# A state-space stretch rebuilt up to its first scan, with the second state's sums moved from GpSimd to TensorE

## What was changed

It reorders four things: the load of `w1` behind the nine reloads; the keys' and values' blocks (keys of block 1 ahead of the input projection, values of block 0 and keys of block 2 behind the skip, values of block i+1 in round i, keys three blocks ahead at the round's end); the halving of the taps ahead of the first residual; and `largest(i)` into round i. The stretch up to the first scan is worked in halves of 512 columns, the last channel tile's convolution is done by TensorE with four diagonal matrices, the table for softplus is loaded ahead by name, and the inputs of round 0 are made by VectorE from B rows that TensorE spreads in PSUM. In rounds 0 to 6 the second state's products are summed by TensorE as well (`SUMS_PE`), and GpSimd's running sum stays zero. The sum of that zero tile near the end stays in the program.

```diff
+SUMS_PE = (0, 1, 2, 3, 4, 5, 6)
...
-            sp.dma_start(w1[:, :], w1_d).then_inc(ld_w1, 16)
             sp.wait_ge(st_kv, 32)
             for j in range(WIN):
                 sp.dma_start(kvg[1 + j * GQ:1 + (j + 1) * GQ, :, :], kv_scr[:, j, :].rearrange("(g i) k -> i g k", i=GQ))\
                   .then_inc(ld_kvg, 16)
-
+            sp.dma_start(w1[:, :], w1_d).then_inc(ld_w1, 16)
...
-                if n >= 4:
+                if n >= 6:
...
-            for n in range(DS):
+            for n in range(2, DS):
                 inputs(n)
...
             root(1, 1)
+            pool.wait_ge(conv_half, 1)
+            for n in range(DC):
+                pool.tensor_scalar(diag[:, n, :], ident, conv_w[:, ET - 1, n:n + 1], None, ALU.mult).then_inc(diag_made, 1)
             scales_of(1)
...
-            input_of(0, 0)
-            input_of(0, 1)
             for i in range(NC - 1):
                 input_of(i + 1, 0)
                 if i + 2 < NC:
                     scales_of(i + 2)
                 input_of(i + 1, 1)
-                sum_of(i)
+                if i not in SUMS_PE:
+                    sum_of(i)
...
-            for m in range(CH):
-                values_of(0, m)
             key_columns(0)
...
+
+            def inner(m):
+
                 act.wait_ge(xz, m + 1)
-                if m < 2:
-
...
+                act.activation(xpad[:, 2 * m:2 * m + 2, :, DC - 1:LP], bank(m, 0, 512)
+                               .rearrange("p (t b l) -> p t b l", t=2, b=B), ACT.Copy).then_inc(xz_sb, 1)
+                for t in range(2 * m, min(2 * m + 2, ET - 1)):
+                    ins = act.activation(acc[:, t, :], bank(m, (t % 2) * T, T), ACT.Identity, bias=conv_b[:, t:t + 1],
+                                         scale=conv_w[:, t, DC - 1:DC])
+                ins.then_inc(xz_sb, 1)
+
+            def gate(m):
+
+                act.wait_ge(xz, 3 + m)
+                act.activation(zT[:, m * 512:(m + 1) * 512], bank((6, 0)[m], 0, 512), ACT.Copy).then_inc(xz_sb, 1)
+
+            inner(0)
+            inner(1)
+            link(act.activation(aneg[:, :, :], a_log, ACT.Exp))
+            act.activation(aneg[:, :, :], aneg[:, :, :], ACT.Copy, scale=-1.0).then_inc(aneg_ready, 1)
+            gate(0)
+            acc_f = acc.rearrange("p t n -> p (t n)")
+            act.wait_ge(conv, 1)
+            act.activation(th[:, 0:512], acc_f[:, 0:512], ACT.Tanh).then_inc(tanh_made, 1)
+            act.wait_ge(pe_step, LAST_TAPS)
+            link(act.activation(acc[:, ET - 1, :], bank(5, 0, T), ACT.Identity, bias=conv_b[:, ET - 1:ET]))
             act.wait_ge(conv, 2)
-            act.activation(th[:, :], acc.rearrange("p t n -> p (t n)"), ACT.Tanh).then_inc(tanh_made, 1)
+            act.activation(th[:, 512:1024], acc_f[:, 512:1024], ACT.Tanh).then_inc(tanh_made, 1)
+            gate(1)
             act.wait_ge(xz_sb, 6)
             act.activation(hst[:, 0, :], zT[:, :], ACT.Tanh, scale=0.5).then_inc(tanh_made, 1)
-            link(act.activation(aneg[:, :, :], a_log, ACT.Exp))
-            act.activation(aneg[:, :, :], aneg[:, :, :], ACT.Copy, scale=-1.0).then_inc(aneg_ready, 1)
-            act.wait_ge(pe_step, DLAT)
-            act.activation(dtT[:, :], bank(7, 0, T), ACT.Copy).then_inc(dt_sb, 1)
-            act.wait_ge(pe_step, DLIN)
-            for t in range(ET):
-                ins = act.activation(th[:, t * T:(t + 1) * T], bank(5 + t // 2, (t % 2) * T, T), ACT.Abs, bias=b_dt[:, t:t + 1])
-                if t % 2:
-                    ins.then_inc(dlin_abs, 1)
-            act.wait_ge(pe_step, DBC)
-            act.activation(bcT[0:S3, :], bank(4, T, T, 0, S3), ACT.Copy).then_inc(dt_sb, 1)
-            act.wait_ge(dlin_abs, 2)
-            link(act.activation(th[:, :], th[:, :], ACT.Exp, scale=-1.0))
-            act.activation(th[:, :], th[:, :], ACT.Ln, bias=1.0).then_inc(sp_ln, 1)
+            act.preload_act_table_set("natural_log_exp_and_others")
+            for m in range(2):
+                act.wait_ge(pe_step, (DLIN0, DLIN1)[m])
+                if m == 0:
+                    act.wait_ge(xc_ready, 2)
+                for t in range(2 * m, 2 * m + 2):
+                    ins = act.activation(th[:, t * T:(t + 1) * T], bank(5 + m, (t % 2) * T, T), ACT.Abs, bias=b_dt[:, t:t + 1])
+                ins.then_inc(dlin_abs, 1)
+                act.wait_ge(dlin_abs, m + 1)
+                link(act.activation(th[:, m * 512:(m + 1) * 512], th[:, m * 512:(m + 1) * 512], ACT.Exp, scale=-1.0))
+            for m in range(2):
+                act.activation(th[:, m * 512:(m + 1) * 512], th[:, m * 512:(m + 1) * 512], ACT.Ln, bias=1.0).then_inc(sp_ln, 1)
             act.wait_ge(aneg_ready, 1)
-            act.wait_ge(delta_ready, 1)
+            act.wait_ge(delta_ready, 2)
...
             decay(0, 0)
+            for m in range(CH):
+                values_of(0, m)
             decay(0, 1)
-            for m in range(CH):
-                values_of(1, m)
             integers(1)
             for i in range(NC - 1):
                 decay(i + 1, 0)
                 key_columns(i + 1)
                 decay(i + 1, 1)
+                for m in range(CH):
+                    values_of(i + 1, m)
                 if i + 2 < NC:
-                    for m in range(CH):
-                        values_of(i + 2, m)
                     integers(i + 2)
...
-                if b:
+                if b == 0:
+                    dve.wait_ge(ld_w1, 16)
+                    taps = w1[:, conv_at:conv_at + ET * DC + ET]
+                    dve.tensor_scalar(taps, taps, 0.5, None, ALU.mult).then_inc(conv_half, 1)
+                else:
                     key_maxima(0)
...
             normalise(1, attended, apart=True)
-            dve.wait_ge(ld_w1, 16)
-            taps = w1[:, conv_at:conv_at + ET * DC + ET]
-            dve.tensor_scalar(taps, taps, 0.5, None, ALU.mult).then_inc(conv_half, 1)
-            dve.wait_ge(conv_half, 1)
-            link(dve.memset(xpad[:, :, :, 0:DC - 1], 0.0))
-            dve.memset(dA[:, :, :, :], 0.0)
+            dve.memset(xpad[:, :, :, 0:DC - 1], 0.0).then_inc(conv_half, 1)
+            dve.memset(dA.rearrange("p s t (b l) -> p (s t b) l", b=B)[:, :, 0:1], 0.0)
+            key_maxima(1)
+            scaled_keys(1)
...
-            largest(0)
...
+                if m == 0:
+                    dve.wait_ge(conv_half, 2)
+                for n in range(DC - 1):
+                    for t in range(2 * m, min(2 * m + 2, ET - 1)):
...
-            dve.wait_ge(tanh_made, 1)
-            dve.scalar_tensor_tensor(out=xc[:, :], in0=th[:, :], scalar=1.0, in1=acc_f, op0=ALU.add, op1=ALU.mult).then_inc(xc_ready, 1)
-            dve.wait_ge(xc_ready, 1)
+            for m in range(2):
+                half_of = slice(m * 512, (m + 1) * 512)
+                dve.wait_ge(tanh_made, m + 1)
+                dve.scalar_tensor_tensor(out=xc[:, half_of], in0=th[:, half_of], scalar=1.0, in1=acc_f[:, half_of],
+                                         op0=ALU.add, op1=ALU.mult).then_inc(xc_ready, 1)
+            dve.wait_ge(xc_ready, 2)
             for t in range(ET):
                 ins = dve.tensor_scalar(hc[:, 0, t, :], xc[:, t * T:(t + 1) * T], dskip[:, t:t + 1], None, ALU.mult)
             ins.then_inc(skip, 1)
-            dve.wait_ge(tanh_made, 2)
+            dve.wait_ge(pe_step, DLAT)
+            dve.tensor_copy(dtT[:, :], bank(7, 0, T)).then_inc(dt_sb, 1)
+            dve.wait_ge(tanh_made, 3)
             dve.scalar_tensor_tensor(out=zT[:, :], in0=hst[:, 0, :], scalar=1.0, in1=zT[:, :], op0=ALU.add, op1=ALU.mult)\
                .then_inc(z_gate, 1)
...
-            key_maxima(1)
-            scaled_keys(1)
...
+            dve.wait_ge(pe_step, DBC)
+            dve.tensor_copy(bcT[0:S3, :], bank(4, T, T, 0, S3)).then_inc(dt_sb, 1)
             dve.wait_ge(acc_read, 1)
-            dve.wait_ge(sp_ln, 1)
             delta_f, u_f = delta.rearrange("p t n -> p (t n)"), u.rearrange("p t n -> p (t n)")
-            dve.scalar_tensor_tensor(out=delta_f, in0=acc_f, scalar=0.0, in1=th[:, :], op0=ALU.max, op1=ALU.add)\
-               .then_inc(delta_ready, 1)
-            dve.wait_ge(delta_ready, 1)
+            for m in range(2):
+                half_of = slice(m * 512, (m + 1) * 512)
+                dve.wait_ge(sp_ln, m + 1)
+                dve.scalar_tensor_tensor(out=delta_f[:, half_of], in0=acc_f[:, half_of], scalar=0.0, in1=th[:, half_of],
+                                         op0=ALU.max, op1=ALU.add).then_inc(delta_ready, 1)
+            dve.wait_ge(delta_ready, 2)
...
+            dve.wait_ge(u_ready, 1)
+            dve.wait_ge(pe_step, B_ROWS)
+
+            def first_input(s):
+
+                dve.tensor_tensor(dbx[:, s], u[:, :, :], bank(4, s * T, T).unsqueeze(1).broadcast_to([P, ET, T]), ALU.mult)\
+                   .then_inc(dbx_ready, 1)
...
+            first_input(0)
+            scan(0, 0)
+            first_input(1)
             for i in range(NC):
```

(109 more changed lines are left out.)

## The computation

```python
x = x + _L0_xattn_ref(_layernorm(x), ctx_2048, itok, ...)   # latent attention, window of 9 keys
x = x + _L0_attn_ref(_layernorm(x), ...)                    # below
x = x + _L0_ffn_ref(_layernorm(x), W1, W2)
x = x + _L1_xattn_ref(_layernorm(x), ctx_2048, ...)         # kv = ctx @ Wkv + bkv; k and v rounded to
                                                            # integers by their own maxima
x = x + _L1_attn_ref(...); x = x + _L1_ffn_ref(...)

def _L0_attn_ref(x, ...):      # B=2, L=128, d_inner 512, 16 states, conv of 4 taps
    xp, z = split(x @ W_in.T)
    xc = silu(conv_b + sum(xpad[:, k:k+l] * conv_w[:, k] for k in range(4)))
    dt, Bm, Cm = split(xc @ W_x.T)
    delta = softplus(dt @ W_dt.T + b_dt)
    dA = exp(delta * -exp(A_log)); dBx = delta * Bm * xc
    h_t = dA_t * h_(t-1) + dBx_t
    y = sum over states of h * Cm + xc * Dp
    return (y * silu(z)) @ W_out.T
```

## Where the time went without the edit

| | before |
|---|---|
| time, median of 3 runs | 473.99 us (473.25 to 474.28) |
| the profiled execution's own time | 474.57 us |
| span of the profile | 472.7 us |
| TensorE busy (matmul / weight load) | 403.9 us, 85% / 306.2 us |
| VectorE busy | 374.0 us, 79% |
| ScalarE busy | 309.0 us, 65% |
| GpSimd busy | 125.2 us, 26% |
| chain that ended last | DVE 36%, PE 34%, issue 13%, ACT 7%, DMA 5% |
| first scan starts / last products of the rounds end | 111.31 us / 207.07 us |
| 130.67 to 187.8 us | rounds of some 11.8 us |

### Its profile

One profiled execution on the slowest core, in us unless ns is written; L12 is line 12 of the kernel. 1 busy time (PEld: TensorE's weight loads), 2 busy tenths in 40 slices (PEclk: granted clock), 3 DMA queues, 4 the chain that ended last, 5 costly groups with the idle time before them and its releaser, 6 DMA issues.

```text
span 472.7 us, 9274 instructions
## 1 busy us (share of the span) xinstructions
PE 403.9 (85%) x3774; PEld 306.2 (65%) x3814; DVE 374.0 (79%) x590; ACT 309.0 (65%) x394; POOL 125.2 (26%) x185
## 2 busy tenths in 40 slices
PE   8899699993888898489976988999989999988897
PEld 5788577762555555247744777777777777775586
DVE  3836623767699999988797999999999999964442
ACT  3247705658466656445387999999999999962110
POOL 4000300024666666610133533331111211100000
PEclk9999869996899989789998999999999999999999
DMA  8899501502011110017926444455555544000000
GB/s 282 293 440 368 78 0 24 223 3 66 22 24 22 24 20 4 0 65 291 411 89 268 179 180 179 179 203 202 229 207 211 205 180 180 1 1 1 0 2 22
DMA packets 13348, 63.58 MB, mean 134 GB/s; under 512 B 5978, under 2 KB 8954, under 8 KB 9850
## 3 DMA queue, kind: packets, MB, share of 16 engines
q1 hardware_dynamic: 12730, 59.45, 33.9%
q0 software_dynamic: 576, 3.54, 2.0%
HBM read 61.84 MB, written 1.15 MB: 133 GB/s over the span
## 4 chain that ended last, share of the span: by engine, by line
DVE 36%; PE 34%; issue 13%; ACT 7%; DMA 5%; SPq 2%; POOL 1%; DVEq 0%; ACTq 0%; POOLq 0%
DVE arena L1325 16%; DVE w L1325 8%; PE ps L1606 5%; DVE arena L1335 4%; PE ps L1967 3%; PE ps L1615 3%; PE ps L1565 2%; SPq L525 2%; PE ps L1501 2%; DMA arena<-in_segg 2%; PE ps L1705 2%; PE ps L1658 2%; DMA arena<-ks_scr 1%; PE ps L1978 1%; DVE arena L1221 1%
## 5 line engine op out<-in xcount | busy, mean ns | idle before, releaser
L1325 DVE CUSTOM_DVE_ANT_0 arena<-ps,arena 128x1024 f32<-128x1024 f32 x88 | 108.4, 1281 | 0.5 <-PE ps L1820 0.5
L1820 PE MATMUL ps<-arena 128*128 128x512 bf16 x216 | 68.1, 382 | 21.9 <-DVE arena L1325 18.7
L963 ACT ACTIVATE arena<-arena 128x4096 uint8<-128x4096 f32 x21 | 78.0, 3715 | 4.1 <-POOL arena L679 3.1
L1843 PEld LDWEIGHTS ps<-cst,arena 128*128 128x128 f32 x512 | 63.6, 141 | 24.8 <-issue 0.9
L1843 PE MATMUL ps<-cst,arena 128*128 128x128 f32 x512 | 77.6, 275 | 0.8 <-ACT arena L977 0.8
L1856 PE MATMUL ps<-vrow,arena 128*128 128x16 f16 x1024 | 59.7, 169 | 0.7 <-DVE arena L1335 0.6
L1856 PEld LDWEIGHTS ps<-vrow,arena 128*128 128x128 f16 x1024 | 53.2, 97 | 2.6 <-DVE arena L1335 1.3
L1325 DVE CUSTOM_DVE_ANT_0 w<-ps,arena 128x1024 f32<-128x1024 f32 x40 | 49.7, 1281 | 2.3 <-DMA arena<-ks_scr 2.3
L977 ACT ACTIVATE arena<-ps 128x512 f32<-128x512 f32 x91 | 47.5, 586 | 5.0 <-PE ps L1843 4.6
L1221 DVE TENSOR_TENSOR_SCAN arena<-arena 128x1024 f32<-128x1024 f32 x16 | 48.5, 3070 | 2.6 <-POOL arena L642 2.6
L1855 PE MATMUL ps<-vrow,arena 128*128 128x16 f16 x728 | 47.6, 170 | 0.2 <-ACT arena L977 0.2
(11 more groups left out here) (265 smaller groups left out, 718.0 us busy)
## 6 DMA issues: line engine op xcount, KB each, us to landing
arena<-ks_scr SPq DMA_DIRECT2D x16, 2048.0 KB, 8.1
arena<-in_w SPq DMA_DIRECT2D x1, 4488.0 KB, 16.4
arena<-in_columns SPq DMA_DIRECT2D x4, 1024.0 KB, 7.9
w<-in_w SPq DMA_DIRECT2D x1, 2927.0 KB, 12.9
arena<-in_w0b SPq DMA_DIRECT2D x1, 2560.0 KB, 16.6
arena<-in_w SPq DMA_DIRECT2D x1, 2048.0 KB, 7.8
arena<-bc_scr SPq DMA_DIRECT2D x16, 128.0 KB, 3.1
arena<-in_fill SPq DMA_DIRECT2D x1, 2048.0 KB, 7.7
```

The source lines that it names most:

```text
L963: act.activation(out8[:, :, 0], s_sb[u % 3], ACT.Exp, bias=nb[:, u % 3:u % 3 + 1], accum_out=zall[:, u:u + 1]).then_inc(p_ready, 1)
L1325: dve.tensor_tensor_reduce(s_sb[slot][:, keys], ps[:, 2 * (c % 2):2 * (c % 2) + 2, :].rearrange("p a n -> p (a n)"), ksb[h % 2][:, keys], ...
L1820: mm = pe.matmul(bank(2 * (c % 2) + m, 0, 512), qz[h // 8][:, h % 8, b * L:(b + 1) * L], kT[:, h // 8, k:k + 512], start=True, stop=True)
L1843: mm = pe.transpose(bank(4 + n % 3, k * P, P), words[:, w:w + P], ident)
```

## A guess before measuring

It took one chain handed between TensorE, VectorE and ScalarE to bound the kernel up to the scan's last round. Five terms summed to 19 to 20 us; less 2 given back, it predicted 456 us, 449 to 465 in 8 cases of 10.

## Measured

The edit saved 3.6% of the run time.

The changed kernel takes 457.21 us (454.17 to 459.49, 4 runs) against 474.13 us before (4 runs): a ratio of 0.9643, with a 95% interval of 0.9585 to 0.9701, or 16.9 us less. The span of the profile went from 472.7 to 454.7 us. A kernel runs in a faster or a slower state: where only the sums were moved, one of the four executions (471.95 us), the one whose profile is shown, was in the slower state and is left out of the ratio.

What follows compares the result with a forecast made beforehand.

Steps and rivals of the forecast that it cites:

- The scans, priced as unchanged: Rounds 1 to 5: scan pairs (5.72 us) shorten a little, TensorE paces at about 12 us a round; 0, or 1 us worse.
- The way to the first scan: Stretch up to the first scan: keys of block 1 moved ahead, half-wise work, early table load, inputs on VectorE; 7 us together.
- The reloads: Latent attention: TensorE's 3.1 us wait for reloaded key rows and the slow 6.34 us projection mostly go; 4 us of 5.7.
- that second point: Latent attention: with the large load queued behind the reloads, the weights land later for the keys that follow; 4 of 5.7 us counted.
- Round 0: First round of the scan: VectorE's 3.92 us wait for keys of block 2 goes, as they are now ready; 4 us.
- The end: Rounds 6 and 7: last scan pair took 7.95 us beside POOL's sum, and TensorE waited for that sum; 4 to 5 us go.
- The 2 us given back: Deduction of 2 us from the summed gain of 19 to 20 us, for the crowded TensorE queue.

## Review

### Why the prediction was right

456 us, with a range of 449 to 465, was forecast and 457.21 us measured. The five terms were to give 19 to 20 us up to the end of the rounds, and 18.9 us came; but three of them were off, one by more than 5 us, and the misses cancelled. That the number came so close is partly luck.

- **The main cause.** Two parts of the change carry most of the 16.9 us: the sums that left GpSimd, and the keys that TensorE now makes a round ahead. With GpSimd's sums put back alone, the kernel took 464.3 us: 7.1 us of the gain. With TensorE's keys put back alone into their old order, it took 465.4 us: 8.2 us, of which its trace shows 5.9 us in rounds 0 to 5. The two overlap and can't be added up: both are needed for rounds of 10.60 us. The sums gain because VectorE's scans stand still while an add on GpSimd runs: a pair of scans takes 5.72 us beside the sum and 4.46 us alone. Adds of 1.89 us for which nobody waits in the rounds lengthened each pair by 0.80 us and the kernel by 3.9 us (3.4 us of it in the rounds, by the trace), so it is the running beside, not the waiting for the sum, that costs in these rounds. The order gains because keys made ahead take away VectorE's waits: 3.9 us in round 0 before, and 0.83 us in each of rounds 1 to 5 where only the sums were moved, a kernel 7.7 us faster than the one before (ratio 0.9837).
- **The scans, priced as unchanged: wrong.** The prediction said that the pairs would shorten "a little", that TensorE would pace rounds 1 to 5 at about 12 us, and that nothing would be gained there. They gained 5.42 us. The scans lost 1.26 us a pair, seen in the old trace if one lays GpSimd's sum over the pair that starts at 163.40 us: the sum ends at 164.79, 1.39 us into it.

```profile
162.44 2.35 POOL L649 TENSOR_TENSOR arena<-arena 128x1024 f32<-128x1024 f32 x1
```

  And TensorE's 11.48 us a round binds only once the keys made ahead are used up: rounds 1 to 3 took 10.60 us each, round 4 11.18 us, round 5 11.48 us.
- **Why a scan stands still.** The Trainium skill's page "SBUF — State Buffer", section "SBUF: two separate sides", says that an operation of VectorE with two SBUF inputs and a GpSimd operation that reads SBUF take one pair of ports as an exclusive lock, held for the whole instruction, so that the later one blocks; and that VectorE's dedicated ports wait for nobody. The traces agree: the scan reads two SBUF tiles and loses nearly the whole overlap (1.26 of 1.39 us), while the products that take one operand from PSUM stay at 1.20 us beside GpSimd's inputs. By that rule the old trace held the gain of some 1.3 us a pair.
- **The way to the first scan, 7 us: half of it, 3.6 us.** Keys of block 1 only changed places with values of block 0, and those took the place of values of block 1 ahead of the skip product. So only one block of values left the stretch (3.60 us of TensorE), and the taps (1.89 us) and the B rows (1.12 us) came in; VectorE waited 1.97 us for the skip product. Moving one of the two halves of those values behind the skip product started the scan 1.70 us earlier, yet the kernel took 457.0 us: TensorE is busy for the whole 12 us of each of six stretches from 110 to 182 us, and the time that VectorE gained it spent waiting for keys.
- **The reloads, 4 us: 1.8 us.** The 6.34 us of the projection were to fall to 3.72. It took 6.74 us, at a granted clock of 0.50 (1.2 GHz) from 58 to 62 us as before, after TensorE had worked 2.85 of 4 us from 50 to 54 and 2.20 of 4 us from 54 to 58. Then keys of block 0 waited for six small steps on GpSimd that start when the weights land, at 61.92 us. The prediction had named that second point, and sized it too small: it holds the keys back at either speed of the projection. With the keys in their old order the projection did take 3.72 us, and the keys of block 0 started at 65.14 us all the same, against 65.66:

```profile
58.09 3.72 PE L1598 MATMUL ps<-arena 128*128 128x256 f32 x16 [0.87 <-ACT arena L808]
65.14 0.38 PE L1633 MATMUL ps<-arena,selb 96*128 96x512 bf16 x1 [3.33 <-POOL arena L610]
```

  With the sums back on GpSimd and with the adds beside the scans it was the same (waits of 3.63 and 3.39 us). After the wait the granted clock was 0.58 to 0.61 from 66 to 70 us in these three, and their first scan came 1.2 to 1.8 us later than in the changed kernel. With the weights' load alone put back ahead of the reloads the kernel took 458.5 us against 457.2, which is within the spread; by its trace the keys of block 0 start 2.1 us later.
- **Round 0, 4 us: 4.7 us.** Right in kind. Before, TensorE had stood idle for 7.76 us ahead of the keys that VectorE waited for; its granted clock was 0.61 from 109 to 122 us, and their first eight products took 3.62 us, not 1.89.
- **The end, 4 to 5 us: 3.4 us.** All of it is shorter scans, 1.26 us in round 6 and 2.08 us in round 7. The last pair still takes 5.87 us, because the inputs of round 7 run on GpSimd until 181.59 us, 1.54 us into it. TensorE's wait for GpSimd's sum, which the forecast also counted (2.93 us), turned into one of 2.51 us for VectorE's products.
- **The 2 us given back.** Of these, 0.9 us were lost behind the rounds: the products end 18.9 us earlier, the span 18.0 us. Behind its wait of 2.51 us TensorE summed at a granted clock of 0.57, four products in 3.68 us where four take 1.72 at full clock.
- What stays open: the rebuilt stretch was not undone part by part, so its 3.6 us are read from the traces alone; and since TensorE sets the end behind it, they can't be added to the rest. Why the granted clock fell during the projection in the changed kernel's execution and not in three of the others isn't shown either.

### What to carry to other kernels

Before work is left on an idle engine because it seems free there, look at what runs beside it: adds on GpSimd that nobody waited for cost VectorE 0.80 us a pair of scans and the kernel 3.9 us. The sum costs 1.72 us on TensorE, more than it cost VectorE, and still paid, as TensorE's 11.48 us a round stay below the 11.8 us that VectorE took before. Where two engines are close to a round's bound, make the consumer's input a round ahead; the lead lets it run at its own pace until it is used up. And once one engine is busy without a gap, the start of the other's chain is no longer worth anything: moving the first scan 1.7 us forward left the time as it was.

### What the runs showed of the hardware that wasn't expected

- VectorE's scans and GpSimd's adds take turns. In the last round with the sums on GpSimd, the sum took 4.32 us, not 2.36, and the pair of scans 7.97 us, not 4.46. From the end of the inputs at 189.90 us to the end of the scans at 196.34 us are 6.44 us, close to the 6.82 us that the pair and the sum take one after the other.
- Small GpSimd operations stretch as well: beside VectorE's product of two SBUF tiles, a 32 x 256 cast took 1.28 us, and one of the same size 0.39 us two operations later.
- An fp32 add of 128 x 1024 on GpSimd took 2.36 us with two different tiles and 1.89 us with one tile read twice.
- With keys in the old order TensorE stood idle for 4.60 us in round 0; its granted clock was 0.72 from 111 to 116 us, and eight key products took 2.88 us, not 1.89.
